# Attention in steps of three key tiles, with three banks for scores and two for the maxima

### Which function is being tuned?

```python
# x (4, 512, 512), ctx (4, 1601, 512), 16 heads of 32, keys = values = ctx
scores = einsum('bhqd,bhkd->bhqk', heads(layernorm(x)), heads(ctx)) / sqrt(32)
scores = where(ki <= qi + (1601 - 512), scores, -10000.)
x = x + tanh(g_xattn) * merge(softmax(scores) @ heads(ctx))
h = silu(layernorm(x) @ w_gate) * (layernorm(x) @ w_up)      # w: 512 x 2048
x = x + tanh(g_ffn) * (keep_2_of_each_4_largest(h) @ w_down)
```

### What does the change do?

The steps hold three key tiles (3, 3, 3, 3, 1) instead of two (seven steps). The third bank of the maxima goes to the scores. The chunks per step become 4, 3, 3, 0, 4 instead of 3, 2, 2, 2, 2, 0, 3; of each step's chunks two are issued ahead of the values and the rest behind them. In the first two periods, where the chunks are spread evenly over the steps ahead of the joining of the maxima, that is 5, 5, 4 instead of 3, 3, 3, 3, 2. The joining of the maxima, the turning and the adding of the attention output and the statistics keep about their places, counted in tiles. In the last period, which has no chunks, the scores go round five banks instead of four.

```diff
-M_BANKS = 3
+M_BANKS = 2
+S_BANKS = 3
+TILES = 3
...
-    STEPS = [list(range(kt, min(kt + 2, KT))) for kt in range(0, KT, 2)]
-    JOIN_STEP = 5
-    TURN_O_STEP, ADD_STEP, STATS_STEP, ROW_STEP = 3, 3, 4, JOIN_STEP
+    STEPS = [list(range(kt, min(kt + TILES, KT))) for kt in range(0, KT, TILES)]
+    JOIN_STEP = 3
+    TURN_O_STEP, ADD_STEP, STATS_STEP, ROW_STEP = 1, 1, 2, JOIN_STEP
     COPY_O_TILE, ROW_TILE = 1, STEPS[ROW_STEP][-1]
-    CHUNKS_AT = [3, 2, 2, 2, 2, 0, 3]
+    CHUNKS_AT = [4, 3, 3, 0, 4]
...
-        ps_s = [es.enter_context(nc.psum_tensor(f"ps_s{i}", [P, 512], F32)) for i in range(2)]
+        ps_s = [es.enter_context(nc.psum_tensor(f"ps_s{i}", [P, 512], F32)) for i in range(S_BANKS)]
...
-        ps_gate, ps_up, ps_down, ps_turn = ps_max[:2], ps_s, ps_o + [ps_m], [ps_max[2], ps_m] + ps_o
+        ps_gate, ps_up, ps_down, ps_turn = ps_max, ps_s[:2], ps_o + [ps_m], [ps_s[2], ps_m] + ps_o
...
+        LAST_BANKS = S_BANKS + M_BANKS
         def score_bank(u, kt):
-            if u == PAIRS - 1 and kt % 4 >= 2:
-                return ps_max[kt % 4 - 2]
-            return ps_s[(KT * u + (kt % 4 if u == PAIRS - 1 else kt)) % 2]
+            if u == PAIRS - 1 and kt % LAST_BANKS >= S_BANKS:
+                return ps_max[kt % LAST_BANKS - S_BANKS]
+            return ps_s[(KT * u + (kt % LAST_BANKS if u == PAIRS - 1 else kt)) % S_BANKS]
...
             def score(u, kt):
-                if u == PAIRS - 1 and kt in (2, 3):
+                if u == PAIRS - 1 and S_BANKS <= kt < LAST_BANKS:
                     pe.wait_ge(max_read, 2 * NCH * PAIRS)
-                elif e >= 2:
-                    pe.wait_ge(exp_done, e - 3 if u == PAIRS - 1 and kt >= 4 else e - 1)
+                elif u == PAIRS - 1 and kt >= LAST_BANKS:
+                    pe.wait_ge(exp_done, e - LAST_BANKS + 1)
+                elif e >= S_BANKS:
+                    pe.wait_ge(exp_done, e - S_BANKS + 1)
...
-                    for pair, i in chunks[:-1]:
+                    for pair, i in chunks[:M_BANKS]:
                         score_max(pair, i)
...
                         for kt in STEPS[-1]:
                             values(u - 1, kt)
-                    for pair, i in chunks[-1:]:
+                    for pair, i in chunks[M_BANKS:]:
                         score_max(pair, i)
```

More of the change, by code:

```diff
@@ L627, in _ @@
                         round_k(*SPLIT_K[u, kt])
-                    if u == 0 and kt % 2 == 1 and kt // 2 in SPLIT_Q:
-                        for n in SPLIT_Q[kt // 2]:
+                    if u == 0 and kt % TILES == TILES - 1 and kt // TILES in SPLIT_Q:
+                        for n in SPLIT_Q[kt // TILES]:
                             round_groups(n)
```

### Where does the old version spend its time?

The page is one execution under the profiler, slowest core; times in us unless marked ns, Lnnn a source line. Parts: engine busy times, 40 slices in busy tenths (PEclk is TensorE's granted clock), DMA queues, the critical chain, the costliest instruction groups (busy, mean ns, idle before and its releaser), DMA issues.

```text
span 216.2 us, 3752 instructions; the slowest of 8 cores (210.4 to 216.2 us)
## 1 busy us (share of the span) xinstructions
PE 201.5 (93%) x1389; PEld 144.0 (67%) x1389; DVE 130.4 (60%) x334; ACT 126.1 (58%) x248; POOL 79.6 (37%) x65
## 2 busy tenths in 40 slices
PE   5669799999997999999999999999999996999995
PEld 2135455665665566666666665469999996998884
DVE  2778986576863465766657702474594373396833
ACT  2256397777863485866658678147676856913010
POOL 9299877294751069260632617100101101100000
PEclk9958999999999599999999999999999999999999
DMA  5889997699998407989000000640598999791002
GB/s 143 227 222 350 221 255 161 143 303 330 361 225 208 166 2 165 216 208 401 24 0 3 0 0 3 215 174 3 145 265 229 270 308 189 150 171 29 0 0 97
DMA packets 7898, 35.58 MB, mean 165 GB/s; under 512 B 1468, under 2 KB 2876, under 8 KB 5704
## 3 DMA queue, kind: packets, MB, share of 16 engines
q1 hardware_dynamic: 6584, 29.58, 46.9%
q0 software_dynamic: 720, 5.24, 12.5%
q10 hardware_dynamic: 576, 0.53, 0.9%
HBM read 28.69 MB, written 0.52 MB: 135 GB/s over the span
## 4 chain that ended last, share of the span: by engine, by line
PE 67%; DMA 11%; DVE 11%; ACT 4%; POOL 2%; SPq 2%; issue 2%; ACTq 0%
PE ps_o L961 17%; PE ps_max L914 12%; PE ps_s L939 10%; PE ps_o L1084 9%; PE ps_s L1067 7%; PE ps_max L1067 7%; DMA w_early_raw<-w_down 5%; DMA k_stack<-kT_lo 3%; DMA x_sb<-x 3%; DVE max_part L704 2%; POOL kT_lo L465 2%; DVE xn L525 2%; SPq L405 2%; DVE xn L532 1%; ACT w_early_lo L599 1%
## 5 line engine op out<-in xcount | busy, mean ns | idle before, releaser
L621 ACT ACTIVATE probs<-ps_s 128x512 f32<-128x512 f32 (+4 forms) x98 | 48.4, 530 | 28.0 <-PE ps_s L939 15.7
L704 DVE TENSOR_REDUCE max_part<-ps_max 128x1 f32<-128x512 f32 (+1 forms) x80 | 49.2, 646 | 24.2 <-PE ps_max L914 23.6
L961 PE MATMUL ps_o<-probs,v_ones 128*33 128x256 f32 (+4 forms) x416 | 49.8, 359 | 0.0
L914 PE MATMUL ps_max<-k_stack,q_stack 96*128 96x512 f32 (+2 forms) x112 | 46.5, 449 | 3.4 <-DVE q_stack L685 1.8
L357 POOL TENSOR_TENSOR k_stack<-k_raw,k_stack 32x512 fp32r<-32x512 f32 (+4 forms) x25 | 31.4, 1283 | 12.2 <-ACT k_stack L573 12.0
L939 PE MATMUL ps_s<-q_stack,k_stack 97*128 97x256 f32 (+1 forms) x196 | 34.2, 293 | 0.1
L914 PEld LDWEIGHTS ps_max<-k_stack,q_stack 96*128 96x128 f32 x112 | 21.5, 203 | 17.8 <-issue 5.6
L961 PEld LDWEIGHTS ps_o<-probs,v_ones 128*33 128x33 f32 (+1 forms) x416 | 19.7, 111 | 19.8 <-issue 4.5
L939 PEld LDWEIGHTS ps_s<-q_stack,k_stack 97*128 97x128 f32 (+1 forms) x196 | 28.8, 191 | 3.6 <-ACT probs L621 1.5
L458 POOL TENSOR_TENSOR w_early_lo<-w_early_raw,w_early_hi 128x512 fp32r<-128x512 f32 x16 | 20.3, 1275 | 19.0 <-ACT w_early_hi L596 19.0
L596 ACT ACTIVATE w_early_hi<-w_early_raw 128x512 fp32r<-128x512 f32 x32 | 20.0, 626 | 3.5 <-DMA w_early_raw<-w_down 3.4
(11 more groups left out here) (141 smaller groups left out, 369.4 us busy)
## 6 DMA issues: line engine op xcount, KB each, us to landing
k_raw<-k SPq DMA_DIRECT2D x8, 600.8 KB, 9.1
w_early_raw<-w_down SPq DMA_DIRECT2D x4, 1024.0 KB, 11.8
w_early_lo<-w_down POOLq DMA_DIRECT2D x4, 1024.0 KB, 11.2
v_ones<-v SPq DMA_DIRECT2D x4, 858.0 KB, 11.9
k_stack<-kT_hi SPq DMA_DIRECT2D x16, 200.2 KB, 4.3
w_early_raw<-w_gate SPq DMA_DIRECT2D x2, 1024.0 KB, 14.6
w_early_raw<-w_up SPq DMA_DIRECT2D x2, 1024.0 KB, 17.9
kT_raw<-kT SPq DMA_DIRECT2D x2, 801.0 KB, 9.0
```

Source lines behind the costliest of these rows:

```text
L621: act.activation(probs[0:K, e % P_RING, :, q0:SQ], score_bank(u, kt)[0:K, :].rearrange("p (h q) -> p h q", h=2)[:, :, q0:SQ], ACT.Exp, sca ...
L704: dve.tensor_reduce(part, bank[:, 0:w], AX.X, ALU.max).then_inc(max_read, 1)
L914: pe.matmul(bank[:, 0:w], q_stack[0:3 * HD, 2 * u + hh, P * t:P * t + P], k_stack[0:3 * HD, slot(2 * u + hh), a:a + w], start=True, stop=T ...
L961: last = pe.matmul(ps_o[u % 2][64 * hh:64 * hh + VW, q0:SQ], v_ones[0:K, g % 2, kt, 2 * (u % 2) + hh, 0:VW], probs[0:K, e % P_RING, hh, q0 ...
```

### How fast was the old version?

| | |
|---|---|
| median of 3 runs | 216.94 us (216.41 to 220.2) |
| profiled execution | 218.01 us, span of its slowest core 216.2 us (cores 210.4 to 216.2) |
| TensorE busy (matmul) | 201.5 us, 93% |
| VectorE busy | 130.4 us, 60% |
| ScalarE busy | 126.1 us, 58% |
| mean granted TensorE clock by core | 0.967 to 0.991 |
| attention periods | from 24.8 us to about 137 us; one in mid-kernel about 13.5 us |

### What was predicted before the run?

TensorE was taken to bound the attention. Added waits less group savings gave +1.5 to +3.5 us for pairs 2 to 6 and +2 for the first two; less what is given back, about +2: 219.0 us, range 213.5 to 223.0.

### What happened to the run time?

The edit cost 3.6% of the run time.

The changed kernel takes 224.26 us (223.68 to 225.25, 4 runs) against 218.57 us of the kernel before; the ratio is 1.0357, interval 1.0311 to 1.0402. The ratio leaves out runs that a lowered clock on some cores made longer, and so is not the quotient of the medians. Run again on another chip, the changed kernel gave 223.72 us and 1.029 (1.019 to 1.039).

A forecast was written before the change was run, and what follows sets the result against it.

The forecast's parts named there:

- 0.7 to 1.2 us at the seam: Last and first step of a period: eight chunks in succession through two banks make TensorE wait 0.7 to 1.2 us.
- 0.3 us behind the addition of the attention output: In step 1, TensorE was to wait 0.3 us more per pair behind VectorE's addition.
- the sum: Added time: +1.5 to +3.5 us for pairs 2 to 6, +2 for the first two; net about +2 us.
- The saving: Fewer chunk, value and score groups on TensorE: about 0.8 us of 13.5 per head pair, some 6 over eight.
- the 0.12 us for each of four groups: Each group of maxima chunks on TensorE pays about 0.12 us beside its columns; groups fall from 12 to 8.
- The 0.05 us for a score group: Fixed cost on TensorE of a score group, perhaps 0.05 us; groups fall from 7 to 5 per head pair.
- The first two periods: Five chunks in each step there were to lose about 1 us net per period, +2 for both.
- What was to be given back: The 1.17 us wait for key copies shrinks as TensorE arrives later, and perhaps the half-clock stretch behind it.
- The strongest way to the other side: Maxima reads keep up, the half-clock stretch goes, 6 us stay saved: near 212 us; faster by over 2% had 0.13.

### Why was the prediction wrong?

It named a mechanism that was there (TensorE waits for VectorE through two banks) and the side, slower, but it put the time at 219.0 us, with 223.0 us as its upper bound, and gave a slowdown of over 2% only a chance of 0.32. The measured time was 224.26 us, ratio 1.0357.

**The main cause.** With two banks for the maxima, TensorE waits for VectorE's reads. The steps of three tiles bunch the chunks (four and four over the seam of two periods), VectorE needs about 0.65 us for a 512-column read, and a bank is free only when the read of two chunks ago has ended. TensorE's weight loads for the chunks stood 13.4 us waiting for those reads in the changed kernel, 4.3 us before. In a regular attention period (one pair of heads), 13.60 us before and 14.86 us after, full reads through two banks cost 1.05 us: with the collision told below taken away in both, cutting the reads to a quarter of the columns took the period from 14.26 to 13.21 us. With steps of two as before and only the banks changed, the periods grew to 14.10 us and the kernel by 2.3%, so about half of it comes with the lost bank alone; that the other half comes with the bunching is argued from the places of the waits. The prediction walked this wait through, 0.7 to 1.2 us at the seam and 0.3 us behind the addition of the attention output; without the collision, full reads cost 0.8 and 0.2 us at the two places, so that was the right size.

**The step that failed most: the 0.3 us behind the addition of the attention output.** The prediction took that addition at its old length, 0.35 us. In the changed kernel it took 0.94 to 0.95 us in periods 4, 5 and 6 and 0.89 us in period 2, because it fell into a subtraction that GpSimd had begun 0.5 us before, and it ended 0.14 us after that one. Steps of three have two of ScalarE's weight roundings, which release GpSimd, in the very step of the addition. Moving the roundings to later tiles brought the addition back to 0.35 us, the wait behind it from 0.76 to 0.17 us, the period from 14.86 to 14.26 us, and the kernel to 221.38 us (ratio 1.0225). That is 0.6 us in three periods and 0.5 in a fourth, 2.3 us in all, which the sum did not have. In the kernel before, the addition ran in a gap between two subtractions (on core 2 one ended at 102.37 us, the addition ran from 102.64 to 102.99, the next subtraction began at 103.14), and where it fell into GpSimd's work on the keys, in period 1 of core 4, it took 1.28 us (from 47.37 us; GpSimd worked without a gap from 43.02 to 49.36). So both lengths were to be read before; what was not done was to move the two to their new places.

The two operations each take part in a lock that the Trainium skill describes (SBUF — State Buffer, Who interferes with whom): VectorE and GpSimd share a pair of ports, and a VectorE instruction with two SBUF inputs is held off by a GpSimd instruction that reads SBUF, for as long as that one lasts. By that rule the trace agrees: the addition, with both tensor inputs in SBUF, ended at 108.84 us and the subtraction at 108.70; the multiplication just ahead of it, whose main input is in PSUM, kept its 0.29 us.

**The saving was put at twice its size.** The prediction counted 0.8 us per period for fewer groups. With short reads and the collision gone, the period was 13.21 us against 13.60, so 0.39 us. By kind, between starts in the timelines of that run and of before: the chunks took 3.6 instead of 4.0 us, near the 0.12 us for each of four groups; the values 5.5 instead of 5.6; the scores and masks 3.5 in both. The 0.05 us for a score group was a guess with no row behind it: four score matmuls took 0.48 us and six 0.71 to 0.77 us, so they are paid one by one. Some of the value groups' saving went to a small wait that even short reads left: the tiny value group still held TensorE for 0.31 us, 0.18 before.

**The first two periods** were put at 1 us net each. Measured on core 2: 0.6 and 1.3 us. That holds in sum.

**What was to be given back** came, though by more than was priced. The sum took 1.5 to 3.5 us off for the wait on the copied keys and for the half-clock stretch behind it, with a price only for the wait, 1.17 us. Before, that wait stood on cores 1, 3 and 4 alone (1.0, 0.6 and 1.2 us), and only core 4, the slowest, had the low clock behind it (0.80 and 0.63 in the windows from 66 to 78 us): its period 3 took 18.10 us, that of the other seven cores 14.0 to 15.2. In the changed kernel it is 14.26 to 14.28 on all eight. Its slowest core, core 5, had a low clock elsewhere (0.81 and 0.91 from 42 to 54 us), which cost 1.35 us in period 1. So the attention of the slowest core grew by 4.0 us, from 113.8 to 117.8, where that of core 2, which had neither, grew by 7.3: 3.3 us were given back. The 0.38 us by which period 3 of core 2 lay above 13.60 before is another wait, of the scores for an exponential that came late behind ScalarE's roundings (the four score matmuls at 73.43 us held TensorE for 0.82 us, elsewhere 0.47); with three score banks it does not come back.

**The sum, as measured.** Per regular period -0.4, +1.05 and +0.6 make about +1.27 us, four times 5.1 us; the first two periods add 1.9 and period 3 adds 0.3, in all 7.3 us on core 2. The forecast had 0.2 to 0.7 us for a regular period, and 3.5 to 5.5 in all ahead of what was given back (five times 0.2 is 1.0 and not the 1.5 that it wrote, so its low end was 3.0). The spans of the slowest cores in the two profiles are 216.2 and 222.9 us: of these 6.7 us the attention makes 4.0, the part behind it 1.6 (78.8 and 80.4), at a granted clock of 0.81 in stretches, and the time ahead of it 1.1 (23.65 and 24.75), which is within the spread of the cores of either kernel. The forecast had neither of the last two. On another chip the same kernel ran without the stretches of 0.81, with the same periods, at a ratio of 1.029.

The strongest way to the other side, reads that keep up and 6 us saved, did not come: even with reads of a quarter of the columns and no collision the kernel took 217.07 us, a ratio of 0.9946 with an interval from 0.9892 to 1.0001, so that no gain is shown.

### What carries over to other kernels?

Banks are spent where the consumer is slowest against the producer's burst: with groups made larger and one bank taken from the chain that is read at 0.65 us a piece, 0.4 us saved per period cost 1.05 us. When work is moved into another step, look also at what the third engine does at that time: an addition on VectorE that was free before cost 0.6 us per period by sitting beside a GpSimd subtraction, and moving four roundings brought it back. And a group's fixed cost is to be read for each kind of operation from two group sizes, not carried over from another kind.

### What did the runs show of the hardware?

- VectorE's addition with both tensor inputs in SBUF takes 0.35 us alone and 0.94 to 0.99 us when it begins 0.4 to 0.5 us into GpSimd's 1.28 us subtraction; its end follows the subtraction's end by 0.14 us (108.84 and 108.70; with short reads 83.82 and 83.68).
- On four cores of one die the clock granted to TensorE had the mean 0.81 over windows of 5 and 10 us in dense feed-forward work, in windows that TensorE was busy throughout (10.00 of 10.00 us); neither of its two levels, 1.2 and 2.4 GHz, gives this alone, and the rows don't tell a mixture from a third rate. The Trainium skill (TensorE: Matmul & The Clock Gate, Part 1) tells of a limiter that takes a whole die to 13/16 of the clock, which is 0.81; the four cores 4 to 7 agree with it, while on another chip the same kernel was granted 1.00 in the same windows of core 5.
- A wait of up to 0.7 us for ScalarE in each step went together with many half-clock stretches: periods that took 16.2 us at full clock took up to 20 us, and the kernel 249.69 us against 216.59. On the core with the highest mean clock, 0.971, it still took 231.7 us. No run here shows whether the waits bring the low clock about.
